# Two dense graph products with a residual and a row normalisation: the residual added before the transposes

**Trace summary.** The page is one execution under the profiler, slowest core; times in us unless marked ns, Lnnn a source line. Parts: engine busy times, 40 slices in busy tenths (PEclk is TensorE's granted clock), DMA queues, the critical chain, the costliest instruction groups (busy, mean ns, idle before and its releaser), DMA issues.

```text
span 376.3 us, 4297 instructions
## 1 busy us (share of the span) xinstructions
PE 363.3 (97%) x1615; PEld 296.3 (79%) x1615; DVE 326.5 (87%) x297; ACT 269.6 (72%) x210; POOL 0.7 (0%) x6
## 2 busy tenths in 40 slices
PE   7899899999999999999999999999999999999992
PEld 5578578888888888888888888888888888888881
DVE  3788788889999997987979799898989989899883
ACT  4776777787898976868777786776867668676730
POOL 0000000000000000000000000000000000000000
PEclk9999999999999999999999999999999999999998
DMA  7999999999999999999999989999999999999700
GB/s 239 405 398 397 412 408 403 417 411 420 421 424 420 410 388 421 339 394 360 373 413 347 415 334 340 428 323 425 370 392 415 365 422 341 423 388 395 297 28 28
DMA packets 26148, 138.71 MB, mean 369 GB/s; under 512 B 2832, under 2 KB 6928, under 8 KB 11280
## 3 DMA queue, kind: packets, MB, share of 16 engines
q1 hardware_dynamic: 26128, 138.44, 92.9%
HBM read 136.33 MB, written 2.10 MB: 368 GB/s over the span
## 4 chain that ended last, share of the span: by engine, by line
PE 84%; DMA 9%; DVE 3%; ACT 1%; SPq 1%; issue 1%; DVEq 0%
PE ps_acc L357 28%; PE ps_acc L346 27%; PE ps_acc L349 27%; DMA raw<-in_a_wide 9%; DVE a_lo L260 2%; PE ps_turn L338 2%; ACT a_hi L191 1%; SPq L165 1%; DVE rows L301 0%; SPq L149 0%; DVE stat L287 0%; DVE rows L280 0%; DVE x_lo L252 0%; ACT sums L199 0%; DVE mean_var L293 0%
## 5 line engine op out<-in xcount | busy, mean ns | idle before, releaser
L260 DVE TENSOR_TENSOR a_lo<-raw,a_hi 128x2048 fp32r<-128x2048 f32 (+2 forms) x142 | 290.2, 2077 | 38.5 <-ACT a_hi L191 37.9
L191 ACT ACTIVATE a_hi<-raw 128x2048 fp32r<-128x2048 f32 (+2 forms) x142 | 245.4, 1749 | 53.4 <-PE ps_acc L349 27.9
L346 PE MATMUL ps_acc<-a_hi,x_hi 128*128 128x512 f32 x256 | 101.6, 397 | 4.2 <-ACT a_hi L191 3.9
L346 PE MATMUL ps_acc<-a_hi,y_hi 128*128 128x512 f32 x256 | 100.4, 392 | 0.0
L349 PE MATMUL ps_acc<-a_hi,x_lo 128*128 128x512 f32 x256 | 99.8, 390 | 0.0
L349 PE MATMUL ps_acc<-a_hi,y_lo 128*128 128x512 f32 x256 | 99.7, 389 | 0.0
L357 PE MATMUL ps_acc<-a_lo,x_hi 128*128 128x512 f32 x256 | 69.3, 391 | 0.3 <-DVE a_lo L260 0.2
L357 PE MATMUL ps_acc<-a_lo,y_hi 128*128 128x512 f32 x256 | 68.5, 389 | 0.0
L346 PEld LDWEIGHTS ps_acc<-a_hi,x_hi 128*128 128x128 f32 x256 | 48.1, 188 | 18.0 <-ACT a_hi L191 4.7
L357 PEld LDWEIGHTS ps_acc<-a_lo,x_hi 128*128 128x128 f32 x256 | 47.5, 188 | 11.8 <-DVE a_lo L260 2.2
L357 PEld LDWEIGHTS ps_acc<-a_lo,y_hi 128*128 128x128 f32 x256 | 48.0, 188 | 10.1
(11 more groups left out here) (18 smaller groups left out, 32.7 us busy)
## 6 DMA issues: line engine op xcount, KB each, us to landing
raw<-in_a_rows SPq DMA_DIRECT2D x64, 1024.0 KB, 8.3
raw<-in_a_cols SPq DMA_DIRECT2D x32, 1024.0 KB, 7.8
raw<-in_a_wide SPq DMA_DIRECT2D x20, 1024.0 KB, 12.4
raw<-in_a_wide SPq DMA_DIRECT2D x22, 512.0 KB, 11.7
out<-rows SPq DMA_DIRECT2D x8, 256.0 KB, 7.8
x_raw<-in_x SPq DMA_DIRECT2D x7, 256.0 KB, 13.1
raw<-in_a_wide SPq DMA_DIRECT2D x4, 256.0 KB, 3.8
x_raw<-in_x SPq DMA_DIRECT2D x1, 192.0 KB, 5.5
```

The source lines that it names most:

```text
L191: nc.scalar.activation(a_hi[:, u % SPLIT, cols(u, h)], raw[:, u % RAW, cols(u, h)], ACT.Copy)\
L260: nc.vector.tensor_tensor(a_lo[:, u % SPLIT, cols(u, h)], raw[:, u % RAW, cols(u, h)], a_hi[:, u % SPLIT, cols(u, h)].bitcast(F32), ALU.su ...
L346: nc.tensor.matmul(acc, side_hi[:, tile], part, start=k == 0, stop=False)
```

**Starting point.**

- median of three runs: 377.76 us (377.59 to 378.23)
- profiled execution: 378.08 us, span 376.3 us
- TensorE busy: 363.3 us (97%)
- VectorE busy: 326.5 us (87%)
- ScalarE busy: 269.6 us (72%)
- HBM: 136.33 MB read, 2.10 MB written, 368 GB/s over the span
- last product ends: 368.7 us into the span

**Task.**

```python
# x: (4096, 128), adj: (4096, 4096), evals: (4096,), t: (1,), all float32
def ref(x, evals, evecs, t):
    t_eff = jnp.clip(t[0], 1e-08, None)
    x_spec = jnp.einsum('nk,nc->kc', evecs, x)
    coefs = jnp.exp(-evals * t_eff)[:, None]
    return jnp.einsum('nk,kc->nc', evecs, coefs * x_spec)

def layernorm(x, eps=1e-05):
    m = jnp.mean(x, axis=-1, keepdims=True)
    v = jnp.var(x, axis=-1, keepdims=True)
    return (x - m) / jnp.sqrt(v + eps)

out = layernorm(x + ref(x, evals, adj, t))
```

**Change tried.** x is also given transposed, as x_turned (channels by rows). Once the low parts of x are made, x_turned is loaded into x_raw in four parts, ahead of the second product. In the second product VectorE adds the residual as it takes a bank from PSUM to SBUF (two units behind), in place of ScalarE's copy. TensorE turns the sum; statistics and normalisation read the turned tile in PSUM, and only the normalised rows are written to SBUF. The last block is added in two halves and turned into two banks, and each half is normalised and stored by itself. The bank of the warm-up transposes becomes the second half's bank.

```diff
--- before.py
+++ after.py
@@ -26,11 +26,13 @@
 SPLIT = 3
 XQ = T * C
 WARM = 15
+HALF = W // 2
+X_PARTS = 4
 EPS = 1e-5
 T_MIN = 1e-8
 
 
-def build(nc, x, a_wide, a_cols, a_rows, evals, t, out):
+def build(nc, x, x_turned, a_wide, a_cols, a_rows, evals, t, out):
     ctx = ExitStack()
     with ctx:
         def sb(name, shape, dt=F32):
@@ -64,7 +66,7 @@
 
         ps_acc = pb("ps_acc", [P, WIDE + 2, W])
         ps_turn = pb("ps_turn", [P, T, C])
-        ps_warm = pb("ps_warm", [P, P])
+        ps_late = pb("ps_late", [P, T, C])
 
         identity_zeroed = sem("identity_zeroed")
         identity_ready = sem("identity_ready")
@@ -72,7 +74,6 @@
         t_loaded = sem("t_loaded")
         neg_t_ready = sem("neg_t_ready")
         coef_ready = sem("coef_ready")
-        eps_ready = sem("eps_ready")
         x_loaded = [sem(f"x_loaded{n}") for n in range(len(X_ENDS) - 1)]
         x_hi_ready = sem("x_hi_ready")
         x_lo_ready = sem("x_lo_ready")
@@ -85,7 +86,10 @@
         turned = sem("turned")
         y_hi_ready = sem("y_hi_ready")
         y_lo_ready = sem("y_lo_ready")
-        rows_ready = sem("rows_ready")
+        eps_ready = sem("eps_ready")
+        x_turned_loaded = sem("x_turned_loaded")
+        added = sem("added")
+        late_turned = sem("late_turned")
         stats_ready = sem("stats_ready")
         mean_ready = sem("mean_ready")
         std_ready = sem("std_ready")
@@ -150,9 +154,22 @@
                              x[X_ENDS[n] * P:X_ENDS[n + 1] * P, :].rearrange("(m p) c -> p m c", p=P))\
                     .then_inc(x_loaded[n], 16)
 
+            def load_x_turned(n):
+
+                sp.wait_ge(x_lo_ready, len(X_ENDS) - 1)
+                part = slice(n * N // X_PARTS, (n + 1) * N // X_PARTS)
+                sp.dma_start(x_raw[:, part], x_turned[:, part]).then_inc(x_turned_loaded, 16)
+
             def store(g):
                 sp.wait_ge(normed, g + 1)
                 sp.dma_start(out[g], rows[:, g % 2].rearrange("p m c -> p (m c)")).then_inc(stored[g % 2], 16)
+
+            def store_half(h):
+
+                g, part = BLOCKS - 1, slice(h * T // 2, (h + 1) * T // 2)
+                sp.wait_ge(normed, g + 1 + h)
+                sp.dma_start(out[g][:, h * HALF:(h + 1) * HALF], rows[:, g % 2, part].rearrange("p m c -> p (m c)"))\
+                    .then_inc(stored[g % 2], 16)
 
             load_x(0)
             for u in range(UNITS):
@@ -167,14 +184,17 @@
                     load_x(1)
                 elif u % T == 1 and u // T + 2 < len(X_ENDS) - 1:
                     load_x(u // T + 2)
+                if u >= PHASE - T and u < PHASE - T + X_PARTS:
+                    load_x_turned(u - PHASE + T)
                 if u == 20:
                     sp.dma_start(coef[:], evals).then_inc(evals_loaded, 16)
                     sp.dma_start(t_col[:], t.rearrange("(a b) -> a b", a=1).to_broadcast([P, 1]))\
                         .then_inc(t_loaded, 16)
             store(BLOCKS - 2)
-            store(BLOCKS - 1)
-            for i in range(2):
-                sp.wait_ge(stored[i], 16 * BLOCKS // 2)
+            store_half(0)
+            store_half(1)
+            sp.wait_ge(stored[0], 16 * BLOCKS // 2)
+            sp.wait_ge(stored[1], 16 * (BLOCKS // 2 + 1))
 
         @block.scalar
         def _(act):
@@ -219,7 +239,8 @@
             round_x(0)
             for u in range(UNITS):
                 for b in due(u, SPLIT - 1):
-                    take_sums(b)
+                    if b < BLOCKS:
+                        take_sums(b)
                 for b in due(u, SPLIT):
                     if b < BLOCKS:
                         round_y(b)
@@ -235,7 +256,6 @@
                     act.wait_ge(evals_loaded, 16)
                     act.wait_ge(neg_t_ready, 1)
                     nc.scalar.activation(coef[:], coef[:], ACT.Exp, scale=neg_t[:]).then_inc(coef_ready, 1)
-            take_sums(2 * BLOCKS - 1)
             take_std(BLOCKS - 1)
 
         @block.gpsimd
@@ -272,20 +292,32 @@
                                                        op0=ALU.mult, op1=ALU.subtract)
                 y.then_inc(y_lo_ready, 1)
 
-            def add_rows(g):
-
-                dve.wait_ge(turned, BLOCKS + g + 1)
-                if g >= 2:
-                    dve.wait_ge(stored[g % 2], 16 * (g // 2))
-                nc.vector.tensor_tensor(rows[:, g % 2], ps_turn[:],
-                                        x_raw[:, g * XQ:(g + 1) * XQ].rearrange("p (m c) -> p m c", c=C), ALU.add)\
-                    .then_inc(rows_ready, 1)
-                dve.wait_ge(rows_ready, g + 1)
-                if g >= 1:
-                    dve.wait_ge(mean_ready, g)
-                for m in range(T):
-                    s = nc.vector.bn_stats(stat6[:, m, :], rows[:, g % 2, m])
-                s.then_inc(stats_ready, 1)
+            def add_x(g):
+
+                b = BLOCKS + g
+                dve.wait_ge(lo_used, last_unit(b) + 1)
+                dve.wait_ge(turned, b - 1)
+                if g == 0:
+                    dve.wait_ge(x_turned_loaded, 16 * X_PARTS)
+                nc.vector.tensor_tensor(sums[:, b % 2], ps_acc[:, bank(b)], x_raw[:, g * W:(g + 1) * W], ALU.add)\
+                    .then_inc(added, 1)
+
+            def add_x_half(h):
+
+                b = 2 * BLOCKS - 1
+                if h == 0:
+                    dve.wait_ge(lo_used, UNITS)
+                    dve.wait_ge(turned, b - 1)
+                part, at = slice(h * HALF, (h + 1) * HALF), (BLOCKS - 1) * W + h * HALF
+                nc.vector.tensor_tensor(sums[:, b % 2, part], ps_acc[:, bank(b), part], x_raw[:, at:at + HALF], ALU.add)\
+                    .then_inc(added, 1)
+
+            def stats(src, m):
+
+                return nc.vector.bn_stats(stat6[:, m, :], src)
+
+            def row_means(g):
+
                 dve.wait_ge(stats_ready, g + 1)
                 if g >= 1:
                     dve.wait_ge(normed, g)
@@ -293,14 +325,55 @@
                     s = nc.vector.bn_aggr(mean_var[:, m, :], stat6[:, m, :])
                 s.then_inc(mean_ready, 1)
 
-            def norm_rows(g):
+            def row_stats(g):
+
+                dve.wait_ge(turned, BLOCKS + g + 1)
+                if g >= 1:
+                    dve.wait_ge(mean_ready, g)
+                for m in range(T):
+                    s = stats(ps_turn[:, m], m)
+                s.then_inc(stats_ready, 1)
+                row_means(g)
+
+            def take_rstd(g):
+
                 dve.wait_ge(std_ready, g + 1)
+                if g >= 1:
+                    dve.wait_ge(normed, g)
                 nc.vector.reciprocal(rstd[:], std[:]).then_inc(rstd_ready, 1)
                 dve.wait_ge(rstd_ready, g + 1)
+
+            def norm(g, src, m):
+
+                return nc.vector.tensor_scalar(rows[:, g % 2, m], src, mean_var[:, m, 0:1], rstd[:, m:m + 1],
+                                               ALU.subtract, ALU.mult)
+
+            def norm_rows(g):
+                take_rstd(g)
+                if g >= 2:
+                    dve.wait_ge(stored[g % 2], 16 * (g // 2))
                 for m in range(T):
-                    r = nc.vector.tensor_scalar(rows[:, g % 2, m], rows[:, g % 2, m], mean_var[:, m, 0:1],
-                                                rstd[:, m:m + 1], ALU.subtract, ALU.mult)
+                    r = norm(g, ps_turn[:, m], m)
                 r.then_inc(normed, 1)
+
+            def last_rows():
+
+                g, src = BLOCKS - 1, lambda m: ps_turn[:, m] if m < T // 2 else ps_late[:, m]
+                dve.wait_ge(turned, 2 * BLOCKS)
+                dve.wait_ge(mean_ready, g)
+                for m in range(T // 2):
+                    stats(src(m), m)
+                dve.wait_ge(late_turned, 1)
+                for m in range(T // 2, T):
+                    s = stats(src(m), m)
+                s.then_inc(stats_ready, 1)
+                row_means(g)
+                take_rstd(g)
+                dve.wait_ge(stored[g % 2], 16 * (g // 2))
+                for h in range(2):
+                    for m in range(h * T // 2, (h + 1) * T // 2):
+                        r = norm(g, src(m), m)
+                    r.then_inc(normed, 1)
 
             nc.vector.memset(eps_col[:], EPS).then_inc(eps_ready, 1)
             low_x(0)
@@ -313,30 +386,50 @@
                     dve.wait_ge(t_loaded, 16)
                     nc.vector.tensor_scalar(neg_t[:], t_col[:], T_MIN, -1.0, ALU.max, ALU.mult)\
                         .then_inc(neg_t_ready, 1)
+                for b in due(u, SPLIT - 1):
+                    if b >= BLOCKS:
+                        add_x(b - BLOCKS)
                 for b in due(u, SPLIT):
                     if b < BLOCKS:
                         low_y(b)
                     else:
-                        add_rows(b - BLOCKS)
+                        row_stats(b - BLOCKS)
                 for b in due(u, SPLIT + 1):
                     if b >= BLOCKS:
```

(34 more changed lines are left out.)

**Outcome.** New time over old: 0.9965, so close to no change.

| | before | after |
|---|---|---|
| median | 377.77 us (377.59 to 378.23) | 376.54 us (376.18 to 376.95) |
| ratio to before | | 0.9965, 95% interval 0.9953 to 0.9977 |
| profiled execution | 378.08 us | 376.28 us |
| its span | 376.3 us | 374.5 us |
| end of the last product | 368.72 us | 368.06 us |

The changed kernel is faster by 0.35%, 1.23 us between the medians. The two profiled spans differ by 1.8 us, more than that; 0.66 us of it is already there when the last product ends, and the sections behind this one ask where it comes from.

What follows compares the result with a forecast made beforehand. TensorE was taken to set the pace around the second product's start, with a serial tail after the last product. Tail savings of 1.26 us and 0.15 us summed to 1.4 us, giving 376.4 us, range 375.8 to 377.5.

Steps and rivals of the forecast that it cites:

- a sum of 1.4 us: In the tail after the last product: 1.26 us from a shorter chain plus an estimated 0.15 us from the store's landing.
- TensorE sets the pace until the last product, and the steady part gains nothing: Around the second product's start TensorE is busy all 30.00 us; no gain expected in the steady part.
- The addition moved ahead on VectorE is ready in time: Steady part: the addition of about 0.69 us ends near 348.2, some 0.8 us before TensorE turns the block.
- The load of 2.1 MB more is hidden: Ahead of the second product: 5.5 us of DMA time over four units, mostly hidden by six raw buffers.
- The case in which the kernel becomes slower: Behind the added load: late raw tiles stall TensorE 2 to 3 us, giving about 378.8 us; chance of slower 0.10.
- VectorE's total work stays the same: Steady part: the addition moves ahead on VectorE without changing that engine's total work.
- The copy, half of the turning and the moved addition are worth 1.26 us: Tail: copy 0.60, half the turning 0.33 and addition 0.70 go; a half addition of 0.37 us comes in.
- Statistics, mean, root and reciprocal keep their length: Tail: these steps of the last block were expected to take as long as before.
- The smaller second store lands 0.15 us sooner: End of the tail: the second store moves half the bytes, taking an estimated 0.15 off 2.0 us to landing.

**Why the prediction was right, and where its sum missed.**

The kernel became faster by 1.23 us, 377.77 to 376.54 us, because the tail behind the last product became shorter: from 7.6 to 6.4 us in the traces. With only the last block in the new way the kernel took 376.56 us, the whole gain; with everything but the last block in the new way it took 377.90 us. The kernel before, timed beside both, took 377.96 us. The prediction forecast 376.4 us by this mechanism, from a sum of 1.4 us. The tail gave 1.14 us: 376.3 - 368.72 = 7.58 before, 374.5 - 368.06 = 6.44 after. That the forecast came within 0.14 us of the measured time is in part luck: two misses made its sum 0.43 us too large, a third made it about 0.15 us too small, and executions of one kernel scatter by more than these misses.

- *TensorE sets the pace until the last product, and the steady part gains nothing.* This held. From about 105 us in to the last product, both kernels' products take 262.45 us, although the copy of 0.6 us left ScalarE for each block of the second product. Behind these 105 us ScalarE's time is not what TensorE waited for, until the copy in the tail.
- *The addition moved ahead on VectorE is ready in time.* This held with more room than thought. It was placed at 347.53 to 348.2 us, behind VectorE's two subtractions, 0.8 us before the turning. It ended at 347.09 us, 1.3 us before it (all events of this trace stand 0.66 us earlier, the turning too). VectorE had finished the subtraction ahead of it sooner than in the old timeline; why was not tried, and nothing hangs on it.
- *The load of 2.1 MB more is hidden.* This held. The DMA traffic went from 378 to 420 GB/s between 170 and 200 us, and ScalarE waited 1.6 us for raw tiles behind it. TensorE, which takes what ScalarE made earlier, did not wait. The case in which the kernel becomes slower, a stall of TensorE of 2 to 3 us, did not occur.
- *VectorE's total work stays the same.* This was wrong: its busy time rose from 326.5 to 329.4 us. The main part is the normalisation, which now reads PSUM in place of SBUF: 32 instructions with some 60 ns more each, 1.9 us. In the steady part it cost nothing.
- *The copy, half of the turning and the moved addition are worth 1.26 us.* The mechanism was right and the size was off. The halves were taken as half of the whole: 0.37 us for an addition of 256 columns and 0.33 us for two transposes. They took 0.44 and 0.45 us, where the whole addition takes 0.70 us and four transposes 0.67 us: as if about 0.2 us of each did not shrink with its size, an estimate from these four figures. Removed were 1.97 - 0.89 = 1.08 us.
- *Statistics, mean, root and reciprocal keep their length, and so, unsaid, does the normalisation.* The first four did, within 0.02 us. The normalisation in the tail grew from 1.12 to 1.37 us. This is the largest miss: a change of source from SBUF to PSUM was taken as free. With the last block in one piece but read from PSUM it took 1.37 us too, and with the last block normalised in SBUF, as before, 1.11 us. So the stretch from the end of the last product to the issue of the last store went from 5.10 us (368.72 to 373.82) to 4.25 us (368.06 to 372.31), 0.85 us less and not 1.26: 1.08 for the shorter pieces, less 0.25 for the normalisation, and 0.02 in gaps.
- *The smaller second store lands 0.15 us sooner.* It was 0.3 us, 2.0 to 1.7. With the halves of addition and turning kept and a single store, the landing was 2.0 us again and the tail 6.7 us, in the one execution of that kernel.

The three pieces of the tail's gain, each from a run: adding before the transposes with the block in one piece, from 7.6 to 7.2 us; addition and turning in halves, to 6.7 us; the store in halves, to 6.4 us. Spans are given to 0.1 us only, but the starts within the traces are finer. From the end of the last product to the issue of the last store it was 5.10 us before, 4.75 with the block in one piece, 4.26 in halves with one store and 4.25 in the changed kernel. So the first piece is 0.35 us, the second 0.49, and the third is the landing alone, 0.3 us.

On the normalisation the Trainium skill, page "VectorE: DVE Perf Modes", section "The perf-mode tier table", says that an fp32 tensor_scalar runs at twice the rate from SBUF, and under "Why PSUM operands drop a tier" that a source in PSUM takes fp32 to the single rate. For 128 elements at the page's 0.96 GHz the difference is an estimated 64 / 0.96 = 67 ns; the traces show 343 against 403 ns, 60 ns, which is near it. On the store the Trainium skill, page "DMA: Bandwidth & Descriptors", section "Anatomy of one DMA — SWDGE (gpsimd) path", has a fixed part of about 2.0 us and bytes / 436e9, fitted for transfers that GpSimd issues; here SyncE issues them. Half of 256 KB less is an estimated 0.3 us by that, and the measured 2.0 to 1.7 us agrees. The fixed part does not: it would give an estimated 2.6 us for the whole store, and 2.0 us were measured from the start of the issue to the landing.

That the last product ended 0.66 us earlier in the changed kernel's trace is not put down to the change. It arises in the first 105 us, where the chain leads over the landings of the first matrix tiles, and executions differ there. The spans of six timed executions of the changed kernel lie between 374.3 and 375.1 us and those of 22 executions of the kernel before between 375.6 and 376.9 us; of the two traces, the changed kernel's (374.5 us) is one of the shorter and the other (376.3 us) is above the middle. A program that was the changed kernel's own up to its last store ended its last product 0.55 us later than the changed kernel's trace. And everything but the last block in the new way, which has the changed kernel's start too, moved the time, by its 95% interval, by between 0.45 us less and 0.23 us more. A real effect of some tenths of a us on the start is not excluded.

**What to carry to other kernels.**

Where one engine sets the pace up to the last product, ask of each part of a change whether it stands behind that product: here only the last block's handling paid, and seven other blocks done the same way moved nothing. Price a halved instruction by more than half: 256 columns cost 0.44 us where 512 cost 0.70. Price a source moved from SBUF to PSUM by the same operation: here it cost the normalisation 60 ns in each instruction and the statistics about 5. An added load of 2.1 MB, in a stretch whose DMA share was 0.96 before it, was free here, with six raw buffers of 1 MB ahead of the pacing engine (fewer buffers were not tried); look at the pacing engine's own waits, not at the load's.

**What the runs showed of the hardware.**

- A tensor_scalar of 128x128 float32 on VectorE took 343 ns with its source in SBUF and 403 ns in PSUM; the statistics of 128x128 took 276 ns in SBUF, and four of them took 0.87 us from SBUF and 0.89 us from PSUM. The source matters for the one and hardly for the other.
- An addition from PSUM took 0.68 to 0.70 us for 512 columns and 0.44 us for 256 in the chain; two transposes of 128x128 took 0.45 us, four took 0.67 us.
- A store of 256 KB landed 2.0 us after the start of its issue, one of 128 KB 1.7 us, with the DMA otherwise idle. In the middle of the kernel, with the matrix loads in flight, the median store of 256 KB took 7.8 us in the kernel before and 7.6 us in the changed one.
